# Local attention with its tiny matmuls in four groups, and the shifted values projected a second time

### What is the reference?

```python
WINDOW, HEADS, DIM_HEAD = 32, 16, 64          # INNER = 1024
def local_attention(q, k, v):                 # b, h, n, d
    bq = q.reshape(b, h, nw, w, d)
    look = lambda t: ...                      # window i sees the keys/values of windows i-1 and i
    bk2, bv2 = look(bk), look(bv)
    sim = einsum('bhwie,bhwje->bhwij', bq, bk2) * QK_SCALE
    attn = softmax(where(mask, -max, sim), -1)
    return einsum('bhwij,bhwje->bhwie', attn, bv2)

for i in range(6):
    # q, k, v = split(shift_tokens(x) @ Wqkv[i]); q, k are normalised, scaled and rotated
    x = attn_layer(shift_tokens(x), ...) + x
    x = ffn_layer(shift_tokens(x), ...) + x
```

### Which lines change?

The DMAs that shift the values are gone. Inputs are staged 160 tokens wide, and the value projection runs twice: once on the tile's own 128 tokens, once on the 128 that begin 32 earlier; ScalarE copies the second result to `b_vp`, which has four buffers now. The order on TensorE in a slot was q, wo, feed-forward part, k, v, turned q, turned k, value products (all), scores (all), feed-forward part, turned output. It is now q, wo, feed-forward part, k, value products of heads 0-7, v, value products of heads 8-15, shifted v, turned q, turned k, feed-forward part, scores (half), turned output, scores (half). VectorE transposes the probabilities ahead of summing them, interleaves the scaling of the output with the rotary additions, and does the scaling of queries and the feed-forward work ahead of the masked scores. ScalarE does the norms' Ln and Exp ahead of the copies of turned queries and keys.

```diff
-PAIR_USERS = ("q", "wo", "k", "v", "tq", "tk", "pv", "s", "f", "ot")
+PAIR_USERS = ("q", "wo", "k", "pv", "v", "vp", "tq", "tk", "f", "s", "ot")
...
-    e = 4 * (i % 2)
+    e = 2 * len(PAIR_USERS) * i % 8
...
 def stage_tile(sp, k, w):
...
-    xs = k.b.xs[w.at % 2]
-    sp.dma_start(xs[0:64, :], k.b.y[0:64, w.cols]).then_inc(s.t_xs, 16)
-    sp.dma_start(xs[64:128, :], k.b.y[64:128, w.cols.start - 1:w.cols.stop - 1]).then_inc(s.t_xs, 16)
+    xs, lo = k.b.xs[w.at % 2], w.cols.start - WIN
+    sp.dma_start(xs[0:64, :], k.b.y[0:64, lo:w.cols.stop]).then_inc(s.t_xs, 16)
+    sp.dma_start(xs[64:128, :], k.b.y[64:128, lo - 1:w.cols.stop - 1]).then_inc(s.t_xs, 16)
...
 def sync_slot(sp, k, t):
     s = k.s
-    if t.y is not None:
-        need(sp, k, s.t_copy, t.y.n * 7 + 5)
-        need(sp, k, s.t_pv, t.y.n - 1)
-        own, last, to = (k.b.v[t.y.at % 4], k.b.v[(t.y.at - 1) % 4], k.b.vp[t.y.at % 2])
-        landed = previous_values(k, t.y)[0]
-        sp.dma_start(to[32:128, :], own[0:96, :]).then_inc(landed, 16)
-        sp.dma_start(to[0:32, :], last[96:128, :]).then_inc(landed, 16)
...
 def tensor_slot(pe, k, t):
...
     if x is not None:
         project("k", 1)
-        project("v", 2)
+    for h in range(2):
+        if z is not None:
+            if h == 0:
+                take_pair(pe, k, t, "pv")
+            need(pe, k, s.t_pt, z.n * 2 + h + 1)
+            pt = k.b.pt[:, 512 * h:512 * h + 512].rearrange("p (r a c q) -> p r a c q", r=2, a=4, c=2)
+            for head in range(8 * h, 8 * h + 8):
+                for c in range(2):
+                    v = (k.b.vp if c == 0 else k.b.v)[z.at % 4]
+                    for j in range(4):
+                        rows = slice(32 * j, 32 * j + 32)
+                        m = nc.tensor.matmul(...)
+            m.then_inc(s.t_pv, 1)
+        if x is not None:
+            project(("v", "vp")[h], 2, WIN * h)
     if y is not None:
...                                             # turned q, turned k
-    if z is not None:
-        take_pair(pe, k, t, "pv")
-        need(pe, k, s.t_pt, (z.n + 1) * 2)
-        need(pe, k, *previous_values(k, z))
-        for head in range(2 * PAIRS):
...
-    if y is not None:
-        take_pair(pe, k, t, "s")
...
     if g is not None:
         take_pair(pe, k, t, "f")
...
-    if z is not None:
-        take_pair(pe, k, t, "ot")
...
+    for h in range(2):
+        if y is not None:
+            if h == 0:
+                take_pair(pe, k, t, "s")
+                need(pe, k, s.t_heads, y.n * 5 + 3)
+            kt = k.b.kt[y.at % 2]
+            for a8 in range(4 * h, 4 * h + 4):
...
+            if h == 1:
+                m.then_inc(s.t_turn, 1)
+        if h == 0 and z is not None:
+            take_pair(pe, k, t, "ot")
+            need(pe, k, s.t_scaled, z.n * 2 + 2)
+            for a8 in range(PAIRS):
+                m = nc.tensor.transpose(...)
+            m.then_inc(s.t_out, 1)
...
 def scalar_slot(act, k, t):
...
+        need(act, k, s.t_proj, x.n * 4 + 4)
+        nc.scalar.copy(k.b.vp[x.at % 4][:, :], bank(k, t.vp, 2)).then_inc(s.t_copy, 1)
...
 def vector_slot(dve, k, t):
...
     if z is not None:
-        for h, pr in enumerate(halves(k.b.p)):
-            need(dve, k, s.t_heads, z.n * 5 + (h + 4))
-            if h == 0:
-                need(dve, k, s.t_rec, z.n * 3)
-            nc.vector.tensor_reduce(k.b.st[:, 16 + 8 * h:24 + 8 * h], pr, AX.X, ALU.add).then_inc(s.t_rec, 1)
-        need(dve, k, s.t_pv, z.n)
+        need(dve, k, s.t_pv, z.n * 2)
         for h in range(2):
             half = slice(512 * h, 512 * h + 512)
+            need(dve, k, s.t_heads, z.n * 5 + (h + 4))
             nc.vector.transpose(k.b.pt[:, half], k.b.p[:, half]).then_inc(s.t_pt, 1)
+        need(dve, k, s.t_rec, z.n * 3)
+        for h, pr in enumerate(halves(k.b.p)):
+            nc.vector.tensor_reduce(k.b.st[:, 16 + 8 * h:24 + 8 * h], pr, AX.X, ALU.add).then_inc(s.t_rec, 1)
```

More of the change, by code:

```diff
@@ L193 @@
 m_used m_xt m_y e_applied e_kmm e_less e_nmm e_nvec m_wa m_wb t_xs t_proj t_copy t_turn t_heads t_cos t_sin
-t_rot t_max t_sub t_rec t_scaled t_pt t_vp_even t_vp_odd t_pv t_o t_out t_y f_st f_norm f_act f_diag f_up f_h f_xn
+t_rot t_max t_sub t_rec t_scaled t_pt t_pv t_o t_out t_y f_st f_norm f_act f_diag f_up f_h f_xn
 f_down f_y w_qkv w_o w_ffn w_sc sc_dg sc_mm sc_bc sc_tab
@@ L250, in hybrid_stack @@
                 wqkv=sb("b_wqkv", 3 * INNER, st), wo=sb("b_wo", INNER, st), wf=sb("b_wf", FFN_W, st),
-                xs=[sb(f"b_xs{i}", 128, st) for i in range(2)], raw=sb("b_raw", 2 * INNER, st), sq=sb("b_sq", 2 * INNER, st),
+                xs=[sb(f"b_xs{i}", WIN + 128, st) for i in range(2)], raw=sb("b_raw", 2 * INNER, st), sq=sb("b_sq", 2 * INNER, st),
                 sp=sb("b_sp", 2 * INNER, st), a=[sb(f"b_a{i}", 2 * INNER, st) for i in range(2)],
@@ L255, in hybrid_stack @@
                 p=sb("b_p", INNER, st), pt=sb("b_pt", INNER, st), st=sb("b_st", 48, st), o=sb("b_o", INNER, st),
-                v=[sb(f"b_v{i}", INNER, st) for i in range(4)], vp=[sb(f"b_vp{i}", INNER, st) for i in range(2)])
+                v=[sb(f"b_v{i}", INNER, st) for i in range(4)], vp=[sb(f"b_vp{i}", INNER, st) for i in range(4)])
             k.f = bundle(x=sb("f_x", CH, st), xc=sb("f_xc", CH, st), sq=sb("f_sq", CH, st), xn=sb("f_xn", CH, st),
@@ L436, in slot @@
                   group=group(g), before=group(g - 1),
-                  **{name: (e + 2 * n) % 8 for n, name in enumerate(PAIR_USERS)}, f2=e + 3)
+                  **{name: (e + 2 * n) % 8 for n, name in enumerate(PAIR_USERS)}, f2=(e + 3) % 8)
 def all_slots(eng, k, a, emit):
@@ L456, in uses @@
 def uses(t, name):
-    if name in "qkv":
+    if name in ("q", "k", "v", "vp"):
         return t.x is not None
@@ L473, in bank_read @@
     if name == "q":
-        need(eng, k, s.t_copy, t.x.n * 7 + 2)
+        need(eng, k, s.t_copy, t.x.n * 8 + 2)
     elif name == "k":
-        need(eng, k, s.t_copy, t.x.n * 7 + 4)
+        need(eng, k, s.t_copy, t.x.n * 8 + 4)
     elif name == "v":
-        need(eng, k, s.t_copy, t.x.n * 7 + 5)
+        need(eng, k, s.t_copy, t.x.n * 8 + 5)
+    elif name == "vp":
+        need(eng, k, s.t_copy, t.x.n * 8 + 6)
     elif name == "tq":
@@ L542, in blocks_sync @@
     all_slots(sp, k, a, sync_slot)
-def previous_values(k, v):
-    return (k.s.t_vp_even, k.s.t_vp_odd)[v.at % 2], v.layer * (16 * LAYER_TILES) + (v.at // 2 + 1) * 32
 def stage_tile(sp, k, w):
@@ L575, in sync_slot @@
     if t.w is not None:
-        need(sp, k, s.t_proj, t.x.n * 3 + 1)
+        need(sp, k, s.t_proj, t.x.n * 4 + 1)
         stage_tile(sp, k, t.w)
@@ L581, in sync_slot @@
     if t.i == 13 and not t.last:
-        need(sp, k, s.t_proj, (t.layer + 1) * (3 * LAYER_TILES))
+        need(sp, k, s.t_proj, (t.layer + 1) * (4 * LAYER_TILES))
         sp.dma_start(k.b.wqkv[:, :], k.dram.watt[bass.ds(t.l + 1, 1), :, 0:3 * INNER].rearrange("a p n -> p (a n)")
@@ L608, in blocks_pool @@
         nc.gpsimd.memset(k.b.y[:, b * BCOL:b * BCOL + PAD], 0.0)
-    nc.gpsimd.memset(k.b.v[3][:, :], 0.0)
     nc.gpsimd.memset(k.b.tiny[:, :], 1e-24)
@@ L640, in pool_slot @@
                 need(pool, k, s.sc_tab, t.x.layer * 8 + min(t.x.at + 1, 8))
-            need(pool, k, s.t_copy, t.x.n * 7 + (2 * i + 1))
+            need(pool, k, s.t_copy, t.x.n * 8 + (2 * i + 1))
             need(pool, k, s.t_rot, t.x.n * 3 + (i - 2))
@@ L649, in pool_slot @@
     if t.x is not None:
-        need(pool, k, s.t_copy, t.x.n * 7 + 7)
+        need(pool, k, s.t_copy, t.x.n * 8 + 8)
         need(pool, k, s.t_rot, t.x.n * 3 + 2)
@@ L685, in tensor_slot, with project @@
     f = ffn_cols(k)
-    def project(name, part):
+    def project(name, part, back=0):
         take_pair(pe, k, t, name)
@@ L690, in project @@
         for n in range(2):
-            m = nc.tensor.matmul(bank(k, at[name] + n), xs[:, :], k.b.wqkv[:, INNER * part + 512 * n:INNER * part + 512 * n + 512],
+            m = nc.tensor.matmul(bank(k, at[name] + n), xs[:, WIN - back:WIN - back + 128], k.b.wqkv[:, INNER * part + 512 * n:INNER * part + 512 * n + 512],
                                  start=True, stop=True)
         m.then_inc(s.t_proj, 1)
-    at = dict(q=t.q, k=t.k, v=t.v)
+    at = dict(q=t.q, k=t.k, v=t.v, vp=t.vp)
     if x is not None:
@@ L726, in tensor_slot @@
         project("k", 1)
-        project("v", 2)
+    for h in range(2):
[9 more added lines that the diff above has]
+                        rows = slice(32 * j, 32 * j + 32)
+                        m = nc.tensor.matmul(k.ps[rows, BANK * t.pv + 64 * head:BANK * t.pv + 64 * head + 64],
+                                             pt[rows, head % 2, head // 2 % 4, c, :], v[rows, 64 * head:64 * head + 64],
+                                             start=(c == 0), stop=(c == 1))
+            m.then_inc(s.t_pv, 1)
+        if x is not None:
+            project(("v", "vp")[h], 2, WIN * h)
     if y is not None:
@@ L788, in tensor_slot @@
```

(61 more changed lines are left out.)

### What does the profiler show before the change?

One profiled execution on the slowest core, in us unless ns is written; L12 is line 12 of the kernel. 1 busy time (PEld: TensorE's weight loads), 2 busy tenths in 40 slices (PEclk: granted clock), 3 DMA queues, 4 the chain that ended last, 5 costly groups with the idle time before them and its releaser, 6 DMA issues.

```text
span 9144.4 us, 237166 instructions
## 1 busy us (share of the span) xinstructions
PE 7073.0 (77%) x99744; PEld 4450.4 (49%) x99744; DVE 4975.5 (54%) x6512; ACT 3093.1 (34%) x4640; POOL 2473.9 (27%) x1738
## 2 busy tenths in 40 slices
PE   7877787777787657878778888677677688888886
PEld 2245555555554215555555555455554344444444
DVE  7866676766665437666666666422222144434441
ACT  7744444444443104444444444200000122232221
POOL 0044454444443225444444444200000000000000
PEclk8889999998998779999999999765556677777777
DMA  0011111111111001111111111000000100000001
GB/s 14 1 42 37 33 39 31 39 36 34 35 36 34 0 18 31 39 31 37 32 40 35 34 38 33 16 0 0 0 0 10 41 1 0 0 0 0 0 10 41
DMA packets 85205, 205.43 MB, mean 22 GB/s; under 512 B 17424, under 2 KB 42256, under 8 KB 81936
## 3 DMA queue, kind: packets, MB, share of 16 engines
q1 hardware_dynamic: 84240, 191.50, 7.0%
HBM read 64.56 MB, written 1.05 MB: 7 GB/s over the span
## 4 chain that ended last, share of the span: by engine, by line
PE 41%; issue 8%; DVE 8%; ACT 2%; POOL 1%; DMA 1%; DVEq 0%; ACTq 0%; POOLq 0%; SPq 0%
PE ps L751 4%; PE ps L1418 3%; PE ps L691 3%; PE ps L1702 3%; PE ps L1732 3%; PE ps L762 2%; PE ps L1751 2%; PE ps L737 1%; PE ps L2091 1%; PE ps L2121 1%; PE ps L1368 1%; DVE g_rec L1513 1%; PE ps L787 1%; PE ps L793 1%; PE ps L1445 1%
## 5 line engine op out<-in xcount | busy, mean ns | idle before, releaser
L647 POOL TENSOR_TENSOR b_sp<-b_raw,b_tab 128x512 f32<-128x512 f32 x768 | 1252.4, 1652 | 696.1 <-ACT b_raw L818 618.7
L691 PE MATMUL ps<-b_wqkv,b_xs 128*128 128x512 f32 x2304 | 1129.5, 629 | 46.9 <-ACT f_ge L877 26.6
L751 PE MATMUL ps<-b_v,b_pt 32*32 32x64 f32 x24576 | 802.9, 222 | 202.7 <-issue 202.6
L751 PE MATMUL ps<-b_vp,b_pt 32*32 32x64 f32 x24576 | 801.2, 223 | 193.4 <-issue 191.5
L927 DVE TENSOR_TENSOR b_a<-b_raw,b_tab 128x1024 f32<-128x1024 f32 x384 | 511.3, 1332 | 570.0 <-ACT b_raw L818 569.0
L657 POOL TENSOR_TENSOR b_p<-b_p,b_st 128x512 f32<-128x512 f32 x384 | 497.3, 1295 | 1160.1 <-DVE b_st L1000 1160.1
L751 PEld LDWEIGHTS ps<-b_v,b_pt 32*32 32x32 f32 x24576 | 653.7, 110 | 256.8 <-issue 256.8
L751 PEld LDWEIGHTS ps<-b_vp,b_pt 32*32 32x32 f32 x24576 | 640.7, 110 | 217.5 <-issue 214.3
L691 PEld LDWEIGHTS ps<-b_wqkv,b_xs 128*128 128x128 f32 x2304 | 447.1, 204 | 556.9 <-issue 552.0
L1794 ACT ACTIVATE g_pr<-ps 128x512 f32<-128x512 f32 x704 | 366.1, 601 | 841.6 <-PE ps L1732 778.7
L762 PE MATMUL ps<-b_kt,b_qt 64*32 64x64 f32 x24576 | 348.3, 234 | 375.5 <-issue 368.2
(11 more groups left out here) (316 smaller groups left out, 13482.6 us busy)
## 6 DMA issues: line engine op xcount, KB each, us to landing
b_vp<-b_v SPq DMA_DIRECT2D x192, 384.0 KB, 3.5
b_vp<-b_v SPq DMA_DIRECT2D x192, 128.0 KB, 3.5
m_w<-in_wexp SPq DMA_DIRECT2D x32, 578.0 KB, 4.4
b_wqkv<-in_watt SPq DMA_DIRECT2D x12, 1536.0 KB, 7.8
b_xs<-b_y SPq DMA_DIRECT2D x384, 32.0 KB, 1.9
f_x<-b_y SPq DMA_DIRECT2D x96, 128.0 KB
b_wf<-in_wffn SPq DMA_DIRECT2D x12, 537.5 KB, 4.6
b_wo<-in_watt SPq DMA_DIRECT2D x12, 512.0 KB, 4.5
```

The source lines that it names most:

```text
L647: m = nc.gpsimd.tensor_tensor(out[:, :, c, :], raw[:, :, 1 - c, :], sin, ALU.mult)
L691: m = nc.tensor.matmul(bank(k, at[name] + n), xs[:, :], k.b.wqkv[:, INNER * part + 512 * n:INNER * part + 512 * n + 512], start=True, stop ...
L751: m = nc.tensor.matmul(k.ps[rows, BANK * t.pv + 64 * head:BANK * t.pv + 64 * head + 64], pt[rows, r, a8 % 4, c, :], v[rows, 64 * head:64 * ...
```

### What were the times without the change?

| | |
|---|---|
| time, median of 3 | 9143.89 us (9137.95 to 9152.38) |
| profiled execution | 9146.17 us, span 9144.4 us |
| PE busy | 7073.0 us, 77% |
| PEld busy | 4450.4 us, 49% |
| DVE busy | 4975.5 us, 54% |
| ACT busy | 3093.1 us, 34% |
| POOL busy | 2473.9 us, 27% |
| DMA moved | 205.43 MB, mean 22 GB/s |
| `b_vp<-b_v` | 192 x 384 KB and 192 x 128 KB, 3.5 us to landing |

### What was predicted before the run?

TensorE was taken to set the pace in local attention, busy 239.69 of 300 us. From 9143.9 us, -580 for stalls, +370 for the second projection and +25 allowed gave 8960 us, range 8760 to 9240.

### What happened to the run time?

Run time went up by 3.0%.

| | before | after |
|---|---|---|
| time, median | 9148.13 us (9137.95 to 9155.85, 4 runs) | 9426.73 us (9420.41 to 9429.59, 4 runs) |
| span of the profiled execution | 9144.4 us | 9418.6 us |
| PE busy | 7073.0 us | 7416.8 us |
| PE "issue" idle in local attention | 784 us | 201 us |
| PE idle there for other engines and DMAs | 219 us | 733 us |

The change makes the kernel slower: ratio 1.0304, 95% interval 1.0286 to 1.0322. The two idle rows are sums of TensorE's waits ahead of local attention's own matmuls, over the whole execution. The rise in busy time (344 us), the fall of the "issue" idle (583 us) and the rise of the other idle (514 us) add up to 275 us; the span grew by 274.

A forecast was written before the change was run, and what follows sets the result against it.

The forecast's parts named there:

- The stalls: TensorE's "issue" idle ahead of value and score products, 730 us over 192 slots; four fifths expected to go, -580 us.
- The second projection: Four more 128x512 matmuls a slot on TensorE, 0.48 us each, 1.9 us a slot: +370 us on the path.
- The allowance of 25 us: Less time between turned keys and scores, and between scores and the next slot's value products: +25 us.
- the softmax chain: Between scores and the next slot's value products, softmax passes through VectorE, GpSimd and ScalarE; covered only by the 25 us.
- The way to the other side: Instructions limited by number, not spacing, or idle becomes VectorE waits: quarter of stalls goes, +190 us, 9330 us; slower 0.22.

### Why was the prediction wrong?

The forecast was 8960 us, from three terms: four fifths of the stalls of TensorE gone (-580 us), the second value projection (+370 us), and a 25 us allowance for a tighter order. The time rose by 279 us instead.

**The stalls: right in size, in part by luck.** The forecast read TensorE's idle time that no engine ends as a shortage of instructions inside the unbroken run of tiny matmuls. It fell from 784 to 201 us, by 583, against 580 forecast. Two errors cancel in this: the forecast had 730 us to begin with, taken from one stretch, and four fifths of it going, where it was three quarters of 784. That the run's length makes this idle, and not the copy inside SBUF, is shown by two kernels: with the new order and the copy kept it was 189 us, with the old order and no copy 690 us. Nor is it only hidden behind the new waits: with the Gelus and the transposes moved, as told below, those waits are halved and it is 90 us. That it is a shortage of instructions is inferred. In the kernel before, TensorE stood for 1.76 us and then for 2.02 us with 126 matmuls between, each with a weight load, so 252 instructions; another 128 lay ahead of the first of the two. In the changed kernel the instruction queue moved 13.27 MB in 810 packets, 16.4 KB each. The Trainium skill (Runtime: NRT & Kernel Launch, Instruction fetch mechanics) says that instructions come in blocks of 16 KiB, or 256, and that crossing a block is "mostly hidden". The trace agrees on the block. If this idle is that crossing, as the count suggests, it was not mostly hidden here: 784 us of it stood in the kernel before.

**The second projection: about the right size where it was put.** The forecast had 370 us. In the new order the kernel with it takes 344 us more than the kernel with the copies in its place. In the old order it costs only 107 us, as TensorE's busy time rose by 284 us and its idle time fell by 164.

**The allowance of 25 us: the step that failed.** The forecast allowed 25 us for what the tighter order would make TensorE wait. Its waits for other engines and DMAs rose from 219 to 733 us, by 514. This is the main cause of the slower time: with two groups of instructions moved, and the four bursts and the second projection kept, the kernel takes 8779.15 us, 648 us less than the changed kernel and 3.9% less than the kernel before. The forecast named the softmax chain but gave it no time of its own, and it did not follow the PSUM pairs. There were two chains.

- *The pair of the output projection.* Each user of a PSUM pair takes the one that the user four places earlier had. The new order put the feed-forward matmuls ahead of the scores, and so gave the output projection the pair that the Gelus of the slot before read last. The number of users, eleven in place of ten, has no part in it: the new order with ten has the same wait, 263 us. ScalarE did the Gelus behind the exponentials and a table load of 1.28 us. TensorE stood 5.7 us once in four slots, 263 us in all. With the Gelus ahead of the exponentials that wait went and the kernel took 9196.37 us, 230 less.
- *The turned probabilities.* The old order had the value projection and the turned queries and keys between a slot's start and its value products; in the new order the value products go ahead of them, and so nearer to the softmax. VectorE still did a cosine product and a reduction ahead of turning the probabilities, and waited idle for the product's input while the probabilities were ready. TensorE waited 262 us for them. With the transposes moved ahead alone, the changed kernel took 9018.29 us, 408 less. The same move gave the kernel before 94 us, so about 300 belong to the new order, if the move is worth the same in both.

With the measured terms the sum comes out: -583 us for the stalls, +344 us for TensorE's busy time and +514 us for the waits are +275 us, and the span of the profiled execution grew by 274 us.

The way to the other side that the forecast did name gave 9330 us by "only a quarter of the stalls goes". Its second half, idle time that turns into waits for VectorE, is near to what happened; but the idle time for instructions went as forecast, and the new waits came on top, more of them ended by ScalarE (263 us for the Gelus, 136 us for the turned keys) than by VectorE (262 us).

Left open: why the "issue" idle fell once more when the transposes moved, from 201 to 100 us and, with the Gelus early, from 206 to 90, and what exactly the waits of 136 us for the turned keys ahead of the scores cost; no kernel changed that alone. Nor was any other part of the new order put back by itself, such as VectorE's feed-forward work ahead of the masked scores.

### What carries over to other kernels?

Idle time in a run of tiny matmuls that no engine ends can be had back by putting long matmuls between them; but each block of matmuls that moves has to be checked for when its inputs are made and, where PSUM goes round in a fixed order, for whose banks it gets and who reads them last. Do that with the durations of the timeline, engine by engine, before any allowance: here moving two groups of instructions in their queues, the Gelus and the transposes, gave 648 us, more than the 583 us of stalls that the change removed. What added work on the limiting engine costs depends on where it stands: the second projection took 107 us where part of it fell into that engine's idle time, and 344 us where none did.

### What did the runs show of the hardware?

TensorE's "issue" idle often comes at a regular count of instructions. In the kernel before, the value products and scores had these two stalls:

```profile
1830.12 0.25 PE L751 MATMUL ps<-b_v,b_pt 32*32 32x64 f32 x3 [1.76 <-issue]
1834.11 0.31 PE L762 MATMUL ps<-b_kt,b_qt 64*32 64x64 f32 x11 [2.02 <-issue]
```

From the first to the second TensorE did 126 matmuls, and 128 from the stall before (1826.38 us) to the first. Each has a weight load of its own, so that is 252 and 256 instructions.

An idle stretch costs more than its length. In the changed kernel, windows around the 5.70 us wait (busy us of PE, PEld, DVE, ACT and POOL, then granted clock, DMA share, GB/s):

```profile
1867.90:1869.80 1.90, 1.90 (x4) 0.63 (x4) 1.72 (x3) 0.00 (x0) 0.16 (x1) 1.00 0.00 0
1869.80:1875.50 5.70, 0.04 (x1) 0.00 (x0) 0.94 (x2) 4.07 (x6) 1.92 (x2) 0.93 0.06 14
1875.50:1881.00 5.50, 5.47 (x19) 4.39 (x20) 4.79 (x7) 1.57 (x2) 3.26 (x2) 0.50 0.01 3
1881.00:1890.00 9.00, 9.00 (x267) 5.52 (x267) 6.03 (x8) 4.92 (x5) 3.28 (x2) 0.97 0.02 4
```

TensorE works from 1875.5 us on, but for 5.5 us at a granted clock of 0.50, the lower of its two levels (1.2 of 2.4 GHz). The 16 matmuls of the output projection take 3.76 us there. In the kernel with the Gelus early they follow the projection of the queries at once, and its timeline has:

```profile
1709.29 2.02 PE L697 MATMUL ps<-b_o,b_wo 128*128 128x128 f32 x16
1711.15 1.02 PE L706 MATMUL ps<-f_xn,b_wf 128*85 128x512 f32 x2
```

The two matmuls of L706 take 1.02 in place of 1.91 us. That the clock falls to half after idle time is also what the Trainium skill says (TensorE: Matmul & The Clock Gate, Part 1: The HAM clock gate).

GpSimd's time for the same instruction moved with the order: the product of keys and norms on 128x1024 took 1911 ns in the kernel before and 2541 ns after the change, the subtraction on 128x512 1295 and 1043 ns. Which of the work beside it makes the difference was not tried.
